# Splitting expert weights into parts: the wide columns' remainders from TensorE and ScalarE to VectorE, the narrow columns' over two places of the schedule

## The chip, the cores and the metric

The kernel runs on one core of a Trainium2 chip. The metric is the device time of one execution in microseconds (us); lower is better. The kernel before took 757.99 us (median of 3 runs, 756.27 to 758.96).

## The reference, cut to what matters

```python
x = L0_attn_base                                  # (16, 256, 256) bf16
x = x + layernorm(attn(layernorm(x)))             # 2 heads of 128
x = x + layernorm(ffn(layernorm(x)))
def ffn(x):                                       # 4096 tokens, 8 experts, top 2, width 688
    logits = xf @ router_w.T
    top_v, top_i = top_k(logits, 2)
    combine = sum(one_hot(top_i, 8) * softmax(top_v)[..., None], axis=1)
    g = einsum('th,efh->etf', xf, gate_w)         # fp32 weights
    u = einsum('th,efh->etf', xf, up_w)
    y = einsum('etf,ehf->eth', silu(g) * u, down_w)
    return einsum('te,eth->th', combine, y)
```

The expert weights are fp32. The kernel multiplies by them as sums of parts of a cheaper type: 960 "wide" columns of each weight chunk as two float32r parts, and 416 "narrow" columns as three bf16 parts. The first part is the weight rounded to the cheaper type; the second is the rounded remainder, weight minus first part; the third what is left of that.

## The kernel before, in words

Rounds. The program has 19 rounds (`ROUNDS`) of twelve positions p = 0 to 11. Every engine runs its own instruction stream in order, and all streams are laid out by the same rounds and positions, so an engine's order is fixed by the order of the code. In round i batch i goes through the first layernorm and the projections, batch i-1 through the softmax, batch i-2 through the output projection, the residual and the routing, and batch i-3 is dispatched to its experts. From round 6 (`FIRST_ROUND`) each round also runs four tiles of 128 dispatched tokens through the expert network; 19 more tiles follow, and then the tail with the last layernorm. Below, "stage of the splits" is rounds 0 to 5.

The splits. `SPLIT_AT` lists 16 places, counted in positions from the start (9 is round 0, p = 9; 13 is round 1, p = 1), one for each weight chunk of 128 x 1376 fp32. By rounds 0 to 5 there are 1, 4, 3, 3, 4 and 1 of them. GpSimd's DMAs (`cast_weights`, L460 and L462) write the rounded first parts of two chunks at a time into `gu_wide` and `gu_narrow`. SyncE's DMA (`load_weights`, L338) loads the unrounded chunk into one of two stages in `arena`. At a chunk's place TensorE computes the remainders (`weight_left`): for two blocks of 480 wide columns identity times the staged weight (L930) plus minus identity times the first part (L932), into banks 0 and 1, then the same for the narrow columns into bank 2 (L934, L935). ScalarE copies them out as the second parts (L690 wide, L692 narrow). One position later TensorE computes the narrow columns' third part in bank 2 again (`weight_last`: L941, L942, L943), which needs the second part that ScalarE has just written (`s_mid`), and ScalarE copies it out (L696).

What stands around the splits in each stream: on TensorE a position's splits come ahead of its attention part; on ScalarE behind it. The attention parts that are named below are L815 (output projection), L829 (scores), L868 and L875 (projections), L730 (transposes, of `work` before the projections and of `payload` before the routing), L887 (transposes of the softmax), L903 (its product with the values), L916 (router), L841 to L845 (places). VectorE begins every round with the layernorm of the new batch (L1016, L1018, L1023), and goes on through the output bias (L1070, p = 1), softmax maxima (L1028, L1030, p = 2), the residual sum (L1080, p = 4), softmax quotients (L1041 to L1045, p = 6), the expert input (L1023 into `payload`, p = 7), the copy of the transposes (L1243, p = 8), values (L1062, p = 9), the next batch's statistics (L1003, p = 10) and the routing (L1091 to L1107, p = 11).

SyncE issues its DMAs in order: the chunk loads, `load_x` (L333), the second load of a batch for the residual, `x_again` (L400, p = 2), and at the start of round 4 seventeen DMAs that write zeros to `expert_sum` (L378, L381). A chunk's load waits until `weight_last` of the chunk two before it is done. `arena` is reused for down weights and hidden activations from round 6, so round 6 waits for all splits.

```python
if p == 0 and i == FIRST_ROUND:
    sp.wait_ge(s_last, WEIGHT_CHUNKS)
```

Of the kernel before, what the change touches and what calls it, by code (L numbers as in the profile page):

```python
# [7 lines left out]
EXPERTS, FFN, TOP_K = 8, 688, 2  # L8
P = 128
# [13 lines left out]
PARTS = 3  # L23
# [17 lines left out]
HI_PAIRS = WEIGHT_CHUNKS // HI_CHUNKS  # L41
STAGES = 2
DOWN_SLOTS = 4
# [8 lines left out]
def build(nc, base, wqT, wkT, wvT, woT, bq, bk, bv, bo, routerT, gate_up, down, out):  # L52
# [9 lines left out]
    with ctx:  # L62
# [16 lines left out]
        hT = arena[:, gated_at + FFN:].rearrange("p (b q t) -> p b q t", b=2, q=2)  # L79
        stage = [arena[:, n * 2 * FFN:(n + 1) * 2 * FFN] for n in range(STAGES)]  # L80
        minus_wide = sb("minus_wide", [P, P], fp32r)
        minus_narrow = sb("minus_narrow", [P, P], bf16)
# [129 lines left out]
        ps_xrow = bank[2][:, 0:P].bitcast(bf16)  # L212
        ps_out = bank[4][:, 0:DIM]


# [31 lines left out]
        s_hi = [sem(f"s_hi{n}") for n in range(HI_PAIRS)]  # L247
        s_stage = [sem(f"s_stage{n}") for n in range(STAGES)]
        s_minus = sem("s_minus")
# [68 lines left out]

        def chunk_thirds(c):

            for k in range(2):
                yield k, gu_wide[:, 2 * c, THIRD_AT[k]:THIRD_AT[k + 1]], gu_wide[:, 2 * c + 1, THIRD_AT[k]:THIRD_AT[k + 1]]

        block = ctx.enter_context(nc.Block())
# [3 lines left out]
        def _(sp):  # L328
# [6 lines left out]
            def load_weights(c):  # L335
                if c >= STAGES:
                    sp.wait_ge(s_last_ps, c - STAGES + 1)
                sp.dma_start(stage[c % STAGES], gate_up[c]).then_inc(s_stage[c % STAGES], 16)  # L338

# [46 lines left out]
            def round_(i, par, m, pair):  # L386
                for p in range(12):
# [3 lines left out]
                    if p == 0 and i == FIRST_ROUND:  # L391
                        sp.wait_ge(s_last, WEIGHT_CHUNKS)
                    if p % 3 == 0 and p < 9 and runs_tiles(m):
                        load_rows(m, p // 3 + 1, chosen(0, par, p // 3 + 1))
                        load_down(m, p // 3, chosen(1, par, p // 3))
# [201 lines left out]
        def _(act):  # L597
            act.wait_ge(s_start, 3)
            act.activation(minus_wide[:, :], identf[:, :], ACT.Copy, scale=-1.0).then_inc(s_minus, 1)
            act.activation(minus_narrow[:, :], identf[:, :], ACT.Copy, scale=-1.0).then_inc(s_minus, 1)  # L600
# [22 lines left out]
            def weighted_out(m, n):  # L623
                j = GROUP * m + n
                act.wait_ge(s_down_used, 3 * j + 3)
                act.wait_ge(s_meta, j + 1)
                if isinstance(m, int) and m == 0:
                    act.wait_ge(s_zeroed, 16 * (ZERO_DMAS + 1))
                wait(act, s_scat[j % Y_SLOTS], 16 * (j // Y_SLOTS))
                act.activation(y_buf[:, j % Y_SLOTS, :], ps_out, ACT.Copy,  # L630
                               scale=meta[:, n, 1:2].bitcast(fp32)).then_inc(s_out, 1)

            def projection(i, dst, ps, n, raw, done):
# [10 lines left out]
            def round_(i, par, m, pair):  # L644
                for p in range(12):
# [41 lines left out]
                    if c is not None:  # L687
                        for k, _, rest in chunk_thirds(c):
                            act.wait_ge(s_left_ps, 3 * c + k + 1)
                            act.activation(rest, ps_gu[k][:, 0:2 * THIRDS[k]], ACT.Copy).then_inc(s_lo, 1)  # L690
                        act.wait_ge(s_left_ps, 3 * c + 3)
                        act.activation(gu_narrow[:, PARTS * c + 1, :], ps_gu[2][:, 0:NARROW], ACT.Copy).then_inc(s_mid, 1)  # L692
                    c = weight_chunk(i, p, 1)
                    if c is not None:
                        act.wait_ge(s_last_ps, c + 1)
                        act.activation(gu_narrow[:, PARTS * c + 2, :], ps_gu[2][:, 0:NARROW], ACT.Copy).then_inc(s_last, 1)  # L696
            rounds(act, round_)
# [23 lines left out]
        def _(pe):  # L721
# [199 lines left out]
            def weight_left(c):  # L921

                if c == 0:
                    pe.wait_ge(s_minus, 2)
                pe.wait_ge(s_stage[c % STAGES], 16 * (c // STAGES + 1))
                pe.wait_ge(s_hi[c // HI_CHUNKS], 32)
                for k, hi, _ in chunk_thirds(c):
                    w = 2 * THIRDS[k]
                    wait(pe, s_lo, 2 * c + k - 1)
                    pe.matmul(ps_gu[k][:, 0:w], identf[:, :], stage[c % STAGES][:, THIRD_AT[k]:THIRD_AT[k] + w],  # L930
                              start=True, stop=False)
                    pe.matmul(ps_gu[k][:, 0:w], minus_wide[:, :], hi, start=False, stop=True).then_inc(s_left_ps, 1)  # L932
                wait(pe, s_last, c)
                pe.matmul(ps_gu[2][:, 0:NARROW], identf[:, :], stage[c % STAGES][:, WIDE:], start=True, stop=False)  # L934
                pe.matmul(ps_gu[2][:, 0:NARROW], minus_narrow[:, :], gu_narrow[:, PARTS * c, :], start=False, stop=True  # L935
                          ).then_inc(s_left_ps, 1)

            def weight_last(c):

                pe.wait_ge(s_mid, c + 1)  # L940
                pe.matmul(ps_gu[2][:, 0:NARROW], identf[:, :], stage[c % STAGES][:, WIDE:], start=True, stop=False)  # L941
                pe.matmul(ps_gu[2][:, 0:NARROW], minus_narrow[:, :], gu_narrow[:, PARTS * c, :], start=False, stop=False)  # L942
                pe.matmul(ps_gu[2][:, 0:NARROW], minus_narrow[:, :], gu_narrow[:, PARTS * c + 1, :], start=False, stop=True  # L943
                          ).then_inc(s_last_ps, 1)

            def round_(i, par, m, pair):
                tiles = runs_tiles(m)
                if isinstance(m, int) and m == 0:
                    pe.wait_ge(s_last, WEIGHT_CHUNKS)
                    pe.wait_ge(s_sel, 2)  # L950
# [34 lines left out]
        def _(dve):  # L985
# [203 lines left out]
            def round_(i, par, m, pair):  # L1189
# [12 lines left out]
                for p in range(12):  # L1202
# [156 lines left out]
```

## Time and profile before

| | us |
|---|---|
| median of 3 runs (lowest to highest) | 757.99 (756.27 to 758.96) |
| profiled execution, whole | 757.74 |
| its span, first to last instruction | 756.0 |
| TensorE matmul busy | 615.4 (81%) |
| VectorE busy | 456.9 (60%) |
| ScalarE busy | 364.8 (48%) |

The whole time of the profiled execution is 1.74 us more than its span. Busy shares are averages over stages: rounds 0 to 5, the expert tiles from round 6 on, and the tail differ. A row of the timeline has the start, the duration, the engine, the line, the operation, what it writes and reads, how many were merged, and in square brackets how long the engine had been idle before and what released it ("issue" means that the profile shows no releaser, and where a DMA was waited for this can stand in its place).

### The profile page before, as it was taken

The numbers are of one execution on the slowest core, as the hardware profiler recorded it, in microseconds if no ns is written. First come the engines' busy times: TensorE is split into PE (matmuls) and PEld (weight loads), VectorE is DVE, ScalarE is ACT, GpSimd is POOL, SyncE is SP. The second block draws the span as 40 slices with busy tenths as digits, with TensorE's granted clock in tenths as the row PEclk, the third lists the DMA queues.
The fourth block names the chain that finished last, engine by engine and source line by source line (L and its number), as shares of the span: only waits on it lengthen the run. The fifth ranks groups of instructions, "written<-read, shape, count | busy, mean of one in ns | idle before, by whom it ended". The sixth has DMA issues, their size and how long they took to land. (4 is left out here: it accounts for less than half of the span.)

```text
span 756.0 us, 14564 instructions
## 1 busy us (share of the span) xinstructions
PE 615.4 (81%) x3550; PEld 455.9 (60%) x3550; DVE 456.9 (60%) x2075; ACT 364.8 (48%) x1037; POOL 279.7 (37%) x354
## 2 busy tenths in 40 slices
PE   3788677568989999899999989988898999999400
PEld 1344334246767677676777767766676777777300
DVE  2447744788787788878879788694651222222080
ACT  3455534435546464655646457453443344343261
POOL 4111403124352534435444353452455222222261
PEclk9999988769999999999999999999999999999955
DMA  8948583034655666666656666555656666666496
GB/s 241 285 136 250 175 315 106 14 110 117 151 133 138 146 155 145 139 156 147 153 139 154 154 144 154 139 149 126 149 150 139 156 160 158 156 157 154 98 290 122
DMA packets 80190, 118.30 MB, mean 156 GB/s; under 512 B 9568, under 2 KB 43488, under 8 KB 80112
## 3 DMA queue, kind: packets, MB, share of 16 engines
q1 hardware_dynamic: 57696, 85.24, 38.9%
q0 software_dynamic: 22416, 32.13, 22.6%
q8 instruction: 35, 0.57, 0.3%
q14 instruction: 43, 0.35, 0.2%
HBM read 92.16 MB, written 26.88 MB: 157 GB/s over the span
## 5 line engine op out<-in xcount | busy, mean ns | idle before, releaser
L779 PE MATMUL bank<-arena 128*128 128x256 f32 (+2 forms) x852 | 226.8, 389 | 0.9 <-ACT arena L621 0.9
L613 ACT ACTIVATE arena<-bank 128x240 f32<-128x240 f32 (+1 forms) x213 | 77.3, 363 | 243.6 <-PE bank L759 243.5
L759 PE MATMUL bank<-gu_wide,xT_buf 128*128 x568 | 168.6, 419 | 1.0 <-DVE xT_buf L1177 0.6
L779 PEld LDWEIGHTS bank<-arena 128*128 128x128 f32 (+2 forms) x852 | 147.3, 193 | 15.6 <-issue 2.1
L1186 DVE TENSOR_TENSOR arena<-arena,bank 128x240 f32<-128x240 f32 (+1 forms) x213 | 82.1, 387 | 107.3 <-ACT arena L613 106.4
L527 POOL DMA_INDIRECT expert_sum<-y_buf,meta x71 | 112.0, 1577 | 18.5 <-issue 10.0
L469 POOL TENSOR_TENSOR ln_std<-ln_var,half 128x2 bf16<-128x2 bf16 x48 | 34.3, 715 | 227.5 <-DVE ln_var L1011 227.5
L759 PEld LDWEIGHTS bank<-gu_wide,xT_buf 128*128 128x128 f32 x568 | 103.1, 190 | 13.9 <-issue 1.5
L767 PE MATMUL bank<-identf,arena 128*128 128x128 f32 (+2 forms) x426 | 82.2, 275 | 11.9 <-ACT arena L621 9.8
L759 PE MATMUL bank<-gu_narrow,xT_buf 128*128 x426 | 88.1, 343 | 0.0
L505 POOL TENSOR_TENSOR pace<-half 128x1 bf16<-128x1 bf16 x87 | 17.3, 199 | 181.3 <-ACT y_buf L630 141.9
L767 PEld LDWEIGHTS bank<-identf,arena 128*128 128x128 f32 (+2 forms) x426 | 56.2, 135 | 39.2 <-issue 14.7
L514 POOL DMA_INDIRECT dispatched<-payload,slot x64 | 64.6, 1009 | 17.4 <-issue 17.4
L1177 DVE CAST xT_buf<-bank 128x256 fp32r<-128x256 bf16 x71 | 30.0, 422 | 55.2 <-PE bank L739 54.8
L759 PEld LDWEIGHTS bank<-gu_narrow,xT_buf 128*128 128x128 bf16 x426 | 42.1, 99 | 34.2 <-issue 2.4
L619 ACT ACTIVATE arena<-bank 128x128 f32<-128x128 f32 x213 | 58.5, 274 | 2.4 <-PE bank L767 2.3
L621 ACT ACTIVATE arena<-bank 112x128 f32<-112x128 f32 (+1 forms) x213 | 59.3, 278 | 0.0
L630 ACT ACTIVATE y_buf<-bank,meta 128x256 f32<-128x256 f32 x71 | 33.9, 477 | 29.7 <-PE bank L779 26.8
L1003 DVE BATCH_NORM_STATS2 ln_stats<-work 128x6 f32<-128x256 bf16 x96 | 36.0, 416 | 6.2 <-DMA work<-in_base_dram 5.6
L739 PE MATMUL bank<-ident,tile_rows 128*128 128x128 bf16 x142 | 20.0, 223 | 23.9 <-issue 15.3
L941 PE MATMUL bank<-arena,identf 128*128 128x416 f32 x32 | 16.1, 585 | 27.7 <-ACT gu_narrow L692 27.7
L930 PE MATMUL bank<-arena,identf 128*128 128x480 f32 x64 | 37.6, 673 | 0.0
(172 smaller groups left out, 920.6 us busy)
## 6 DMA issues: line engine op xcount, KB each, us to landing
arena<-in_down_dram SPq DMA_DIRECT2D x213, 256.0 KB, 2.9
arena<-in_gate_up_dram SPq DMA_DIRECT2D x16, 688.0 KB, 4.7
gu_wide<-in_gate_up_dram POOLq DMA_DIRECT2D x8, 960.0 KB, 7.0
tile_rows<-dispatched SPq DMA_DIRECT2D x71, 65.0 KB
work<-in_base_dram SPq DMA_DIRECT2D x32, 128.0 KB, 2.7
out_dram<-work POOLq DMA_DIRECT2D x16, 256.0 KB
expert_sum<-y_buf SPq DMA_DIRECT2D x16, 256.0 KB, 4.5
gu_narrow<-expert_sum SPq DMA_DIRECT2D x8, 512.0 KB, 7.0
```

The lines of the kernel that those rows point to most:

```text
L469: pool.tensor_tensor(ln_std[:, which, :], ln_var[:, which, :], half[:, :], ALU.pow).then_inc(s_root[which], 1)
L514: pool.indirect_dma_start(out=dispatched, out_offset=bass.IndirectOffsetOnAxis(ap=slot[:, par, n:n + 1], axis=0), in_=payload[:, par * 4 + ...
L527: pool.indirect_dma_start(out=expert_sum, out_offset=bass.IndirectOffsetOnAxis(ap=meta[:, n, 0:1], axis=0), in_=y_buf[:, j % Y_SLOTS, :], ...
L613: act.activation(gated[k], ps_gu[k][:, 0:w], ACT.Silu).then_inc(s_gated, 1)
L619: act.activation(hT[:, K % 2, 0, :], ps_hT[:, 0:P], ACT.Copy)
L621: act.activation(hT[0:size, K % 2, 1, :], ps_hT[0:size, P:2 * P], ACT.Copy).then_inc(s_hT, 1)
L759: last = pe.matmul(ps_gu[k][:, 0:w], x[:, n % 2, q // parts], weights.rearrange("p a n -> p (a n)"), start=(q == 0), stop=(q == CHUNKS * p ...
L767: last = pe.transpose(ps_hT[0:size, q * P:(q + 1) * P], gated[k][:, q * P:q * P + size], identf[:, :])
L779: last = pe.matmul(ps_out, hT[0:size, K % 2, q, :], down_w[0:size, K % DOWN_SLOTS, q * DIM:(q + 1) * DIM], start=(k == 0 and q == 0), stop ...
L930: pe.matmul(ps_gu[k][:, 0:w], identf[:, :], stage[c % STAGES][:, THIRD_AT[k]:THIRD_AT[k] + w], start=True, stop=False)
L1003: ins = dve.bn_stats(ln_stats[:, which, t, :], src[:, t, :])
L1186: dve.tensor_tensor(gated[k], gated[k], ps_gu[k][:, w:2 * w], ALU.mult).then_inc(s_h, 1)
```

## The change

VectorE forms the wide columns' second part with one subtraction of 128 x 960 elements for each chunk, staged weight minus first part, from SBUF to SBUF, at the end of the chunk's position in its stream. TensorE's four wide matmul steps and ScalarE's two wide copies are gone, with `minus_wide`. The narrow columns keep their matmuls: the second part goes to bank 0 at the chunk's place, and the third to bank 1 at the place of the next chunk, ahead of that chunk's second part (the last chunk's third part two positions after its place). The stages are apart: two for wide columns, released by VectorE's subtraction (`s_lo`), and three for narrow ones, released by `weight_last` (`s_last_ps`). Each chunk is loaded by two DMAs, narrow first, with a wait each. Round 6 waits for `s_lo` as well.

```diff
-STAGES = 2
+STAGES, NARROW_STAGES = 2, 3
...
+        ps_left, ps_last = bank[0], bank[1]
...
             def load_weights(c):
-                if c >= STAGES:
-                    sp.wait_ge(s_last_ps, c - STAGES + 1)
-                sp.dma_start(stage[c % STAGES], gate_up[c]).then_inc(s_stage[c % STAGES], 16)
+                wait(sp, s_last_ps, c - NARROW_STAGES + 1)
+                sp.dma_start(stage_narrow[c % NARROW_STAGES], gate_up[c, :, WIDE:]
+                             ).then_inc(s_stage_narrow[c % NARROW_STAGES], 16)
+                wait(sp, s_lo, c - STAGES + 1)
+                sp.dma_start(stage_wide[c % STAGES], gate_up[c, :, 0:WIDE]).then_inc(s_stage_wide[c % STAGES], 16)
...
+            def weight_last(c):
+                act.wait_ge(s_last_ps, c + 1)
+                act.activation(gu_narrow[:, PARTS * c + 2, :], ps_last[:, 0:NARROW], ACT.Copy).then_inc(s_last, 1)
...
                     if c is not None:
-                        for k, _, rest in chunk_thirds(c):
-                            act.wait_ge(s_left_ps, 3 * c + k + 1)
-                            act.activation(rest, ps_gu[k][:, 0:2 * THIRDS[k]], ACT.Copy).then_inc(s_lo, 1)
-                        act.wait_ge(s_left_ps, 3 * c + 3)
-                        act.activation(gu_narrow[:, PARTS * c + 1, :], ps_gu[2][:, 0:NARROW], ACT.Copy).then_inc(s_mid, 1)
-                    c = weight_chunk(i, p, 1)
-                    if c is not None:
-                        act.wait_ge(s_last_ps, c + 1)
-                        act.activation(gu_narrow[:, PARTS * c + 2, :], ps_gu[2][:, 0:NARROW], ACT.Copy).then_inc(s_last, 1)
+                        act.wait_ge(s_left_ps, c + 1)
+                        act.activation(gu_narrow[:, PARTS * c + 1, :], ps_left[:, 0:NARROW], ACT.Copy).then_inc(s_mid, 1)
+                        if c > 0:
+                            weight_last(c - 1)
+                    if weight_chunk(i, p, 2) == WEIGHT_CHUNKS - 1:
+                        weight_last(WEIGHT_CHUNKS - 1)
...
             def weight_left(c):
...
-                for k, hi, _ in chunk_thirds(c):
-                    w = 2 * THIRDS[k]
-                    wait(pe, s_lo, 2 * c + k - 1)
-                    pe.matmul(ps_gu[k][:, 0:w], identf[:, :], stage[c % STAGES][:, THIRD_AT[k]:THIRD_AT[k] + w],
-                              start=True, stop=False)
-                    pe.matmul(ps_gu[k][:, 0:w], minus_wide[:, :], hi, start=False, stop=True).then_inc(s_left_ps, 1)
+                wait(pe, s_mid, c)
+                pe.matmul(ps_left[:, 0:NARROW], identf[:, :], stage_narrow[c % NARROW_STAGES], start=True, stop=False)
+                pe.matmul(ps_left[:, 0:NARROW], minus_narrow[:, :], gu_narrow[:, PARTS * c, :], start=False, stop=True
+                          ).then_inc(s_left_ps, 1)
...
                 for p in range(12):
                     n, k = p // 3, p % 3
-                    c = weight_chunk(i, p, 1)
-                    if c is not None:
-                        weight_last(c)
                     c = weight_chunk(i, p, 0)
                     if c is not None:
+                        if c > 0:
+                            weight_last(c - 1)
                         weight_left(c)
+                    if weight_chunk(i, p, 2) == WEIGHT_CHUNKS - 1:
+                        weight_last(WEIGHT_CHUNKS - 1)
...
+                    c = weight_chunk(i, p, 0)
+                    if c is not None:
+                        dve.wait_ge(s_stage_wide[c % STAGES], 16 * (c // STAGES + 1))
+                        dve.wait_ge(s_hi[c // HI_CHUNKS], 32)
+                        dve.tensor_tensor(gu_wide[:, 2 * c + 1, :], stage_wide[c % STAGES],
+                                          gu_wide[:, 2 * c, :].bitcast(fp32), ALU.subtract).then_inc(s_lo, 1)
```

TensorE at the start of round 2, before (L815 is the output projection, L829 the scores, L930 to L935 one chunk's `weight_left`, L941 and what follows its `weight_last`):

```order
L815 MATMUL bank5<-attn_w,work 128x256 x4
L829 MATMUL bank6<-work 128x256 x2
L829 MATMUL bank7<-work 128x256 x2
L930 MATMUL bank0<-arena,identf 128x480
L932 MATMUL bank0<-gu_wide,minus_wide 128x480
L930 MATMUL bank1<-arena,identf 128x480
L932 MATMUL bank1<-gu_wide,minus_wide 128x480
L934 MATMUL bank2<-arena,identf 128x416
L935 MATMUL bank2<-gu_narrow,minus_narrow 128x416
L730 MATMUL bank5<-ident,work 128x128 x4
L941 MATMUL bank2<-arena,identf 128x416
```

The same place now, where line numbers of this code are one higher (L816 is L815 before), `weight_last` is L937 to L939 and `weight_left` L929 and L930:

```order
L816 MATMUL bank5<-attn_w,work 128x256 x4
L830 MATMUL bank6<-work 128x256 x2
L830 MATMUL bank7<-work 128x256 x2
L937 MATMUL bank1<-arena,identf 128x416
L938 MATMUL bank1<-gu_narrow,minus_narrow 128x416
L939 MATMUL bank1<-gu_narrow,minus_narrow 128x416
L929 MATMUL bank0<-arena,identf 128x416
L930 MATMUL bank0<-gu_narrow,minus_narrow 128x416
L731 MATMUL bank5<-ident,work 128x128 x4
L869 MATMUL bank6<-work,attn_w 128x256 x4
```

The four wide steps are gone, and the third part that stands here is the previous chunk's; nothing of a split is left between the transposes L731 and the projection L869.

VectorE in round 3 around position 8, before (quotients, expert input, copy of the transposes, values):

```order
L1045 TENSOR_SCALAR work<-work,sm_inv 128x256 x4
L1016 RECIPROCAL ln_inv<-ln_std 128x2
L1018 TENSOR_SCALAR work<-work,ln_mean 128x256 x2
L1023 TENSOR_SCALAR payload<-work,ln_inv 128x256 x4
L1243 COPY work<-bank 128x1024
L1062 TENSOR_TENSOR work<-work,row_bias 128x512
L1065 TENSOR_SCALAR work<-work 128x512
```

The same place now (line numbers here are two lower, L1261 is the subtraction):

```order
L1043 TENSOR_SCALAR work<-work,sm_inv 128x256 x4
L1014 RECIPROCAL ln_inv<-ln_std 128x2
L1016 TENSOR_SCALAR work<-work,ln_mean 128x256 x2
L1021 TENSOR_SCALAR payload<-work,ln_inv 128x256 x4
L1241 COPY work<-bank 128x1024
L1261 TENSOR_TENSOR gu_wide<-arena,gu_wide 128x960
L1060 TENSOR_TENSOR work<-work,row_bias 128x512
L1063 TENSOR_SCALAR work<-work 128x512
```

The subtraction stands in VectorE's one stream, between two steps of the attention.

SyncE's DMAs at the start of round 4, before (L378 and L381 are the zeros, L333 `load_x`, L400 `x_again`):

```order
L378 DMA expert_sum<-y_buf 128x512 x15
L381 DMA expert_sum<-y_buf 128x256
L338 DMA arena<-in_gate_up_dram 128x1376 [waits s_last_ps]
L333 DMA work<-in_base_dram 128x2x256 [waits s_xn]
L400 DMA work<-in_base_dram 128x2x256 [waits s_x1]
```

And now (L335 loads the narrow columns, L338 the wide ones):

```order
L378 DMA expert_sum<-y_buf 128x512 x15
L381 DMA expert_sum<-y_buf 128x256
L335 DMA arena<-in_gate_up_dram 128x416 [waits s_last_ps]
L338 DMA arena<-in_gate_up_dram 128x960 [waits s_lo]
L331 DMA work<-in_base_dram 128x2x256 [waits s_xn]
L401 DMA work<-in_base_dram 128x2x256 [waits s_x1]
```

The order of the transfers is kept; the chunk's load is two DMAs, the second of which waits for VectorE.

## Rows read from the trace of the kernel before

**Rows 1.** Busy time by round (rounds 1 to 5, then the rest), columns in its heading
```profile
core 0: us, PE busy (x) PEld busy (x) DVE busy (x) ACT busy (x) POOL busy (x), PEclk, DMA share, GB/s
...
23.31:45.24 21.93, 16.30 (x68) 9.06 (x67) 8.90 (x28) 10.72 (x22) 3.48 (x5) 0.92 0.72 214
45.24:72.03 26.79, 21.19 (x109) 12.16 (x108) 16.99 (x72) 16.44 (x32) 5.78 (x8) 1.00 0.74 215
72.03:98.89 26.86, 20.25 (x101) 11.24 (x100) 18.05 (x84) 13.64 (x28) 8.69 (x11) 0.94 0.59 173
98.89:135.63 36.74, 27.43 (x112) 14.87 (x111) 18.10 (x85) 15.07 (x31) 7.07 (x9) 0.81 0.58 202
135.63:161.33 25.70, 10.20 (x68) 5.75 (x66) 21.05 (x106) 10.91 (x20) 7.06 (x9) 0.61 0.14 37
161.33:756.00 594.67, 509.91 (x3066) 397.22 (x3066) 368.46 (x1683) 289.53 (x889) 237.51 (x276) 0.95 0.62 149
```

**Rows 2.** TensorE's waits from 0 to 170 us: total, times, longest
```profile
PE bank L941 <- ACT gu_narrow L692: 27.7, 16, 3.0
```

**Rows 3.** Timeline of TensorE, one chunk in round 3
```profile
72.15 0.97 PE L930 MATMUL bank<-arena,identf 128*128 128x480 f32 x2
...
74.19 0.86 PE L934 MATMUL bank<-arena,identf 128*128 128x416 f32 x2
...
75.07 0.38 PE L829 MATMUL bank<-work 128*128 128x256 bf16 x2
...
77.53 0.96 PE L941 MATMUL bank<-arena,identf 128*128 128x416 f32 x2 [2.08 <-ACT gu_narrow L692]
...
78.69 0.17 PE L841 MATMUL bank<-mask,before 128*128 128x8 bf16 x1
```

**Rows 4.** VectorE's groups by shape, 0 to 180 us: count, busy us, mean ns
```profile
L1003 DVE BATCH_NORM_STATS2 ln_stats<-work 128x6 f32<-128x256 bf16 x34 | 12.8, 417 | 5.9 <-DMA work<-in_base_dram 5.6
...
L1080 DVE TENSOR_TENSOR work<-work 128x512 bf16<-128x512 bf16 x5 | 2.1, 426 | 8.7 <-issue 8.6
...
L1186 DVE TENSOR_TENSOR arena<-arena,bank 128x240 f32<-128x240 f32 x4 | 1.6, 401 | 1.4 <-ACT arena L613 1.4
...
L1186 DVE TENSOR_TENSOR arena<-arena,bank 128x208 f32<-128x208 f32 x2 | 0.7, 368 | 0.0
```

**Rows 5.** VectorE's waits in round 1
```profile
DVE sm_total L1041 <- ACT work L665: 2.3, 1, 2.3
```

**Rows 6.** VectorE's waits in round 4
```profile
DVE logits L1091 <- PE bank L916: 5.9, 1, 5.9
DVE work L1080 <- issue: 4.9, 1, 4.9
...
DVE work L1028 <- ACT work L655: 2.6, 1, 2.6
```

**Rows 7.** VectorE's waits in round 5
```profile
DVE work L1028 <- ACT work L655: 1.9, 1, 1.9
DVE work L1070 <- ACT work L651: 0.9, 1, 0.9
```

**Rows 8.** Timeline of SyncE's DMA issues, around the start of round 4
```profile
95.92 11.54 SPq L378 DMA_DIRECT2D expert_sum<-y_buf  x16
...
109.38 0.50 SPq L400 DMA_DIRECT2D work<-in_base_dram  x1
```

**Rows 9.** Timeline of VectorE, three steps of rounds 3 and 4
```profile
84.40 0.43 DVE L1080 TENSOR_TENSOR work<-work 128x512 bf16<-128x512 bf16 x1 [3.73 <-issue]
...
101.00 0.43 DVE L1070 TENSOR_TENSOR work<-work,row_bias 128x512 bf16<-128x512 bf16 x1 [0.91 <-ACT work L651]
...
114.74 0.43 DVE L1080 TENSOR_TENSOR work<-work 128x512 bf16<-128x512 bf16 x1 [4.87 <-issue]
```

**Rows 10.** Timeline of a `weight_last` of round 4 at the lower clock
```profile
113.58 1.52 PE L941 MATMUL bank<-arena,identf 128*128 128x416 f32 x2 [2.02 <-ACT gu_narrow L692]
...
115.58 1.87 PE L868 MATMUL bank<-work,attn_w 128*128 128x256 bf16 x8
```

More of the change, by code:

```diff
@@ L79, in build @@
         hT = arena[:, gated_at + FFN:].rearrange("p (b q t) -> p b q t", b=2, q=2)
-        stage = [arena[:, n * 2 * FFN:(n + 1) * 2 * FFN] for n in range(STAGES)]
-        minus_wide = sb("minus_wide", [P, P], fp32r)
+        stage_wide = [arena[:, n * WIDE:(n + 1) * WIDE] for n in range(STAGES)]
+        stage_narrow = [arena[:, STAGES * WIDE + n * NARROW:STAGES * WIDE + (n + 1) * NARROW]
+                        for n in range(NARROW_STAGES)]
         minus_narrow = sb("minus_narrow", [P, P], bf16)
@@ L247, in build @@
         s_hi = [sem(f"s_hi{n}") for n in range(HI_PAIRS)]
-        s_stage = [sem(f"s_stage{n}") for n in range(STAGES)]
+        s_stage_wide = [sem(f"s_stage_wide{n}") for n in range(STAGES)]
+        s_stage_narrow = [sem(f"s_stage_narrow{n}") for n in range(NARROW_STAGES)]
         s_minus = sem("s_minus")
@@ L317, in weight_chunk @@
             return SPLIT_AT.index(at) if at in SPLIT_AT else None
-        def chunk_thirds(c):
-            for k in range(2):
-                yield k, gu_wide[:, 2 * c, THIRD_AT[k]:THIRD_AT[k + 1]], gu_wide[:, 2 * c + 1, THIRD_AT[k]:THIRD_AT[k + 1]]
         block = ctx.enter_context(nc.Block())
@@ L392, in round_ @@
                         sp.wait_ge(s_last, WEIGHT_CHUNKS)
+                        sp.wait_ge(s_lo, WEIGHT_CHUNKS)
                     if p % 3 == 0 and p < 9 and runs_tiles(m):
@@ L598, in _ @@
             act.wait_ge(s_start, 3)
-            act.activation(minus_wide[:, :], identf[:, :], ACT.Copy, scale=-1.0).then_inc(s_minus, 1)
             act.activation(minus_narrow[:, :], identf[:, :], ACT.Copy, scale=-1.0).then_inc(s_minus, 1)
@@ L923, in weight_left @@
                 if c == 0:
-                    pe.wait_ge(s_minus, 2)
-                pe.wait_ge(s_stage[c % STAGES], 16 * (c // STAGES + 1))
+                    pe.wait_ge(s_minus, 1)
+                pe.wait_ge(s_stage_narrow[c % NARROW_STAGES], 16 * (c // NARROW_STAGES + 1))
                 pe.wait_ge(s_hi[c // HI_CHUNKS], 32)
-                for k, hi, _ in chunk_thirds(c):
-                    w = 2 * THIRDS[k]
-                    wait(pe, s_lo, 2 * c + k - 1)
-                    pe.matmul(ps_gu[k][:, 0:w], identf[:, :], stage[c % STAGES][:, THIRD_AT[k]:THIRD_AT[k] + w],
-                              start=True, stop=False)
-                    pe.matmul(ps_gu[k][:, 0:w], minus_wide[:, :], hi, start=False, stop=True).then_inc(s_left_ps, 1)
-                wait(pe, s_last, c)
-                pe.matmul(ps_gu[2][:, 0:NARROW], identf[:, :], stage[c % STAGES][:, WIDE:], start=True, stop=False)
-                pe.matmul(ps_gu[2][:, 0:NARROW], minus_narrow[:, :], gu_narrow[:, PARTS * c, :], start=False, stop=True
+                wait(pe, s_mid, c)
+                pe.matmul(ps_left[:, 0:NARROW], identf[:, :], stage_narrow[c % NARROW_STAGES], start=True, stop=False)
+                pe.matmul(ps_left[:, 0:NARROW], minus_narrow[:, :], gu_narrow[:, PARTS * c, :], start=False, stop=True
                           ).then_inc(s_left_ps, 1)
@@ L940, in weight_last @@
                 pe.wait_ge(s_mid, c + 1)
-                pe.matmul(ps_gu[2][:, 0:NARROW], identf[:, :], stage[c % STAGES][:, WIDE:], start=True, stop=False)
-                pe.matmul(ps_gu[2][:, 0:NARROW], minus_narrow[:, :], gu_narrow[:, PARTS * c, :], start=False, stop=False)
-                pe.matmul(ps_gu[2][:, 0:NARROW], minus_narrow[:, :], gu_narrow[:, PARTS * c + 1, :], start=False, stop=True
+                wait(pe, s_last, c)
+                pe.matmul(ps_last[:, 0:NARROW], identf[:, :], stage_narrow[c % NARROW_STAGES], start=True, stop=False)
+                pe.matmul(ps_last[:, 0:NARROW], minus_narrow[:, :], gu_narrow[:, PARTS * c, :], start=False, stop=False)
+                pe.matmul(ps_last[:, 0:NARROW], minus_narrow[:, :], gu_narrow[:, PARTS * c + 1, :], start=False, stop=True
                           ).then_inc(s_last_ps, 1)
@@ L949, in round_ @@
                     pe.wait_ge(s_last, WEIGHT_CHUNKS)
+                    pe.wait_ge(s_lo, WEIGHT_CHUNKS)
                     pe.wait_ge(s_sel, 2)
```

## The prediction

> **What bounds the kernel now.** I read the busy time by round first, because the change touches rounds 0 to 5 only [rows 1]. Its first five lines are rounds 1 to 5, cut where VectorE begins each (the first L1016); the last is all that follows. The reader is to see that rounds 1 to 5 take 161.33 - 23.31 = 138.0 us, that TensorE is busy for 16.30 of 21.93 us in round 1 and about three quarters of rounds 2 to 4, and that in round 5, which has a single chunk left, it is busy for 10.20 of 25.70 us while VectorE is busy for 21.05.
>
> The waits come next. TensorE waits 27.7 us, 16 times, for ScalarE's copy of the narrow second part [rows 2]. In rounds 1 to 4 TensorE's busy time is 16.30 + 21.19 + 20.25 + 27.43 = 85.2 us; with nearly all of the 27.7 us that is about 110 of the 112.3 us from 23.31 to 135.63. So there TensorE's stream, with a stop at every chunk, sets the pace, and everything else waits for it. In round 5 it is VectorE: busy time 21.05, waits 1.9 + 0.9 [rows 7], and the remaining 1.85 us are small gaps between dependent instructions.
>
> From 161.33 on TensorE is busy for 509.91 of 594.67 us [rows 1], without splits. The change has nothing there, so what rounds 0 to 5 lose or gain should reach the end unchanged.
>
> **What the change removes.** One chunk shows it [rows 3]: the wide steps run from 72.15 to 74.19, 2.04 us; `weight_left`'s narrow part from 74.19 to 75.07, 0.88 us; L941 has waited 2.08 us by 77.53, and `weight_last` takes until 78.69, 1.16 us. The change takes the 2.04 us away and moves `weight_last` one chunk later, when the copy it needs is long written. For 16 chunks that is 16 x 2.04 = 32.6 us and up to 27.7 us on TensorE, some 60 us. ScalarE's wide copies go too; ScalarE is busy for at most 16.44 of 26.79 us in these rounds [rows 1], so I count nothing for them. What TensorE keeps in round 3 is 20.25 - 3 x 2.04 = 14.1 us of work: no longer the pace.
>
> **What is late next: VectorE.** It gets 16 subtractions of 128 x 960 fp32. No row shows one. Nearest is the fp32 product with one operand in PSUM [rows 4]: 401 ns for 240 columns, 368 for 208, so 33 / 32 = 1.03 ns a column and 401 + 720 x 1.03 = 1143 ns for 960. The other product-like row, 128 x 512 bf16 from SBUF, takes 426 ns, in proportion 426 x 960 / 512 = 800 ns. The slowest streaming row for its columns is L1003, 417 ns for 256, in proportion 1560 ns. I take 1.15 us, with 0.80 and 1.56 as ends, because the fp32 row has the data type of the change.
>
> The Trainium skill ("VectorE: DVE Perf Modes", section "The perf-mode tier table") bears on the choice between these two rows: tensor_tensor runs on 16-bit data at twice the rate of fp32, which stays at one element a cycle, 2293 ns for 2048. By the bf16 row the sum would come out 15 x 0.35 = 5 us lower, by this rule it stays; no row here shows the instruction itself.
>
> Now each round as VectorE's own time: its busy time, its small gaps (round 5's 1.85 us for 106 instructions, scaled by count), the subtractions, and the waits that stay.
>
> Round 0: its subtraction stands ahead of a wait for the next batch, which is part of the 5.6 us that L1003 waits for loads [rows 4]; no cost.
>
> Round 1, four chunks: 8.90 + 0.5 + 4 x 1.15, and the 2.3 us for ScalarE's exponentials [rows 5], is 16.3 us. The DMA engines were 0.72 busy in 21.93 us [rows 1]; the same bytes in 16.3 us need 0.97. I take 17.2 (0.92), between 16.3 and the old 21.9: 4.7 us less.
>
> Round 2, three chunks: 16.99 + 1.26 + 3.45 = 21.7. To it comes the wait for the router (L1091). In round 4 it was 5.9 us [rows 6], with a chunk's wide steps and stop in the way; without these 2.04 + 2.1 us and behind 1.15 us more of VectorE's work about 0.6 is left, at full clock. In round 5 there is none. Since TensorE will be idle more and its clock lower at times, I take 1.2, from 0 to 3. So 22.9: 3.9 less.
>
> Round 3, three chunks: 18.05 + 1.47 + 3.45 + 1.2 = 24.2. `x_again` is now behind the load of a chunk, which waits for the round's first subtraction. That ends an estimated 4.5 us into the round, so `x_again` goes out at about 5.2 and lands 114.74 - 109.38 = 5.4 later [rows 8, 9], at 10.6. VectorE was ready for it at 84.40 - 3.73 - 72.03 = 8.6 [rows 9] and is 1.15 later now, 9.8. Wait 0.8, round 25.0: 1.9 less.
>
> Round 4, four chunks: 18.10 + 1.48 + 4.6 + 1.2 = 25.4. `x_again` stands behind the seventeen zero writes: it landed 114.74 - 95.92 = 18.8 us after their first issue [rows 8, 9]. That issue came 3.0 us ahead of the round; it will follow round 3's subtraction at position 8, an estimated 5 us ahead (3 to 7), so `x_again` lands 13.8 us into the round. VectorE was ready at 114.74 - 4.87 - 98.89 = 11.0, of which 2.6 and 0.9 were waits for the splits [rows 6, 9]; with two subtractions instead it is 9.8. Wait 4.0, where 4.9 stood. Round 29.4: 7.3 less. The largest gain is here, since all three of TensorE's burdens (four chunks, their stops, a low clock) met in this round.
>
> Round 5, one chunk: 21.05 + 1.85 + 1.15, and 1.0 of the old 2.8 us of waits, is 25.05: 0.65 less.
>
> Sum: 4.7 + 3.9 + 1.9 + 7.3 + 0.65 = 18.45 us. The profiled execution took 757.74 us, its span 756.0 and 1.74 around it, which stay. 757.74 - 18.45 = 739.3. The median of the runs is 757.99, 0.25 above, which is nothing here.
>
> Added waits: VectorE now waits for the wide stage and the first part; behind it stands the whole attention, and TensorE with it. The wide stage is reloaded after the subtraction two chunks earlier, a time of two chunks, at least 8 us in round 1 and more later, so I count it in round 1 only. SyncE's wait for `s_lo` has `load_x` and `x_again` behind it, counted in rounds 3 and 4.
>
> **Rivals.**
> *The clock halves TensorE's links.* Round 5, with TensorE at 10.20 of 25.70 us, ran at a granted clock of 0.61; round 2, at 21.19 of 26.79, at 1.00 [rows 1]. Rounds 2 to 4 will lie between. At the lower of the two levels (1.2 of 2.4 GHz) a `weight_last` takes 115.58 - 113.58 = 2.00 us [rows 10] against 1.16, so a chunk 3.5 against 2.04, and with its transposes and products the router comes some 2.3 us later in rounds 2 to 4: 739.3 + 6.9 = 746. For it: the idle time that the change leaves. Against it: a TensorE that is slower is also busier.
> The Trainium skill ("TensorE: Matmul & The Clock Gate", section "HAM oscillation") states the mechanism: gaps in the feed throttle the clock, and the work after each gap starts slow. By this rule the time is 746, by round 2's row 739; round 5's row agrees with it.
> *The loads hold.* Round 1 keeps most of its length because its chunks can't come faster, and the zeros start no earlier: 4.7 + 3 us of the gain go, 747. For it: DMA 0.97 busy would be needed. Against: 0.72 includes loads that round 1 doesn't need.
> *Nothing of the waits stays.* VectorE runs through, 16.3 + 21.7 + 23.0 + 24.2 + 24.05 = 109.2 us for 138.0: 729.
> *The gain does not come through.* The start of round 6 or the stage behind it is set by something that isn't moved: 757.7. Against: VectorE's own stream leads up to 161.33.
> *VectorE pays more than TensorE saves, and the kernel is slower.* The subtraction has two fp32 operands in SBUF while loads write there, and stands in the stream that paces the rounds. From 1.15 + 18.45 / 15 = 2.4 us on, the gain is gone; at 2.6 us the time is 739.3 + 15 x 1.45 = 761. Against: 2.6 us would be 2.7 ns a column, where the slowest row shows 1.63.
>
> **How the numbers follow.** Forecast 0.55; clock 0.14; loads 0.08; no waits 0.13; gain lost 0.04; slower 0.06. Faster is the sum of the first four, 0.90, same 0.04, slower 0.06, where 0.3% (2.3 us) is about what a measurement of this kernel can tell from no change. The range, 729 to 749, reaches from the case without waits to the clock and the loads with 2 us of the subtraction's upper end (15 x 0.41 = 6 us); it leaves out the last two cases and the far ends.
>
> **What the profile after would show.** The subtraction at about 1.15 us, 16 times. No wait of TensorE for ScalarE's narrow copies. Round starts at about 23.3, 40.5, 63.4, 88.4, 117.8 and 142.9. In round 4 a wait of 4 us at L1080's place. A granted clock below 1.00 in rounds 2 to 4. The forecast is wrong if round 1 keeps its 21.9 us, if the subtraction is over 1.6 us, or if the expert tiles take other than 594.7 us.

## The result, and the profile after

The changed kernel took 733.07 us, median of 4 runs (732.66 to 735.5), where the kernel before took 757.13 beside it (753.39 to 758.96, 4 runs): a ratio of 0.9695, 95% interval 0.9651 to 0.9739. Ratios, here and below, leave disturbed runs out; medians and spans of runs do not. The prediction was 739.3 with a range of 729 to 749. The profiled execution after took 733.25 us, its span 731.4.

Busy time by round of the kernel after, cut at the same instruction as [rows 1] (VectorE's first instruction of a round, now L1014); the last line is all behind round 5:

```profile
core 0: us, PE busy (x) PEld busy (x) DVE busy (x) ACT busy (x) POOL busy (x), PEclk, DMA share, GB/s
27.53:44.04 16.51, 13.37 (x59) 7.52 (x60) 12.90 (x32) 8.89 (x18) 4.30 (x5) 0.79 0.97 293
44.04:67.08 23.04, 14.11 (x76) 7.96 (x74) 19.79 (x74) 10.50 (x21) 6.59 (x8) 0.78 0.84 242
67.08:90.75 23.67, 12.73 (x79) 7.23 (x78) 21.16 (x87) 9.03 (x19) 9.93 (x11) 0.78 0.65 182
90.75:119.72 28.97, 15.59 (x84) 8.38 (x82) 21.96 (x88) 11.02 (x23) 7.18 (x9) 0.76 0.70 244
119.72:143.62 23.90, 8.71 (x69) 5.44 (x67) 22.03 (x107) 10.28 (x19) 7.16 (x9) 0.72 0.15 40
143.62:731.40 587.78, 506.24 (x3066) 395.87 (x3066) 368.54 (x1683) 289.48 (x889) 237.12 (x276) 0.96 0.64 151
```

Rounds 1 to 5 take 116.1 us instead of 138.0. In rounds 2, 3 and 5 VectorE is busy for 86 to 92% of the round, and TensorE for 36 to 61%: the pace has passed from one to the other. Round 1 took 16.51 us with the DMA engines 0.97 busy, the share that the prediction had worked out for a round of 16.3 us. Two other lines of the table weren't forecast: round 1 begins at 27.53, not 23.31, and what is behind round 5 takes 587.78 us, not 594.67.

The subtraction, all 16 of them, by its line (minimum, median and maximum in ns; first and last start):

```profile
L1261 DVE TENSOR_TENSOR gu_wide<-arena,gu_wide x16: 1142/1151/1158, 21.1 to 120.8; 128x960 fp32r<-128x960 f32 x16
```

VectorE's waits from 27.53 to 143.6 us (total, times, longest), which answer to [rows 5 to 7], and the one of TensorE's that answers to [rows 2]:

```profile
DVE work L1078 <- issue: 5.4, 1, 5.4
DVE logits L1089 <- PE bank L917: 3.9, 3, 2.2
DVE gu_wide L1261 <- DMA arena<-in_gate_up_dram: 1.8, 1, 1.8
DVE ln_inv L1014 <- POOL ln_std L470: 1.6, 2, 0.9
```

```profile
PE bank L888 <- DVE work L1043: 27.8, 5, 7.2
...
PE bank L937 <- ACT gu_narrow L635: 3.8, 5, 1.6
```

TensorE's stops for the narrow copies have shrunk from 27.7 us to 3.8, and now it waits 27.8 us for VectorE. What is left of the stops is of another kind: L635 copies out the third part of the chunk before, so TensorE waits there for bank 1 to come free and not for a second part. VectorE itself waits for the router (3.9 us in rounds 2 to 4), once, in round 4, for the residual sum's second operand (L1078, 5.4 us), and once, in round 1, for a chunk's wide columns (L1261, 1.8 us).

### The profile page after: what moved, and what is told of

The parts are those of the page before. It is cut to its first block and busy times, and to the rows that moved or that the text cites. A ratio compares the mean times of both kernels' runs of the same rounds, so it can differ in the third digit from the quotient of the medians.

```text
span 731.4 us, 14404 instructions
## 1 busy us (share of the span) xinstructions
PE 580.6 (79%) x3454; PEld 437.2 (60%) x3454; DVE 472.9 (65%) x2091; ACT 347.3 (47%) x1004; POOL 282.4 (39%) x354
## 5 line engine op out<-in xcount | busy, mean ns | idle before, releaser
L470 POOL TENSOR_TENSOR ln_std<-ln_var,half 128x2 bf16<-128x2 bf16 x48 | 37.0, 771 | 201.3 <-DVE ln_var L1009 201.1
L888 PE MATMUL bank<-ident,work 128*128 128x128 bf16 x128 | 11.6, 243 | 31.0 <-DVE work L1043 30.9
L740 PEld LDWEIGHTS bank<-ident,tile_rows 128*128 128x128 bf16 x142 | 12.1, 98 | 37.8 <-issue 23.9
```

Of the source, the lines that this page charges most:

```text
L470: pool.tensor_tensor(ln_std[:, which, :], ln_var[:, which, :], half[:, :], ALU.pow).then_inc(s_root[which], 1)
```

## The experiments

**Both kernels once more.** No edit: how much of the table above is the change, and how much is one execution?

> The kernel before, profiled once more. Round 6 begins 17.7 us earlier with the change (143.62 against 161.33 us), but the whole execution is 24.5 us shorter: 6.9 us come from the expert tiles and the tail, whose code is the same. Theory C1: these are single stops of TensorE for a tile's rows, after which the granted clock falls or does not, and they differ from one execution to the next. Then this profile has round 6 at 161 us within 1 us, and a stage behind it that differs from the 594.7 us seen before, by 1 to 7 us. Theory C2: the length belongs to the kernel. Then it is 594.7 within 0.7 us again.

> The changed kernel, profiled once more. C1: round 6 at 143.6 us within 1 us, and behind it a stage that differs from the 587.8 us seen first, between 586 and 595. C2: 587.8 within 0.7 us again.

758.82 and 733.61 us. First and last two lines of the same table, for the kernel before again and for the kernel after again:

```profile
26.73:48.90 22.17, 16.54 (x69) 9.27 (x68) 8.90 (x28) 10.85 (x23) 3.47 (x5) 0.92 0.70 210
...
140.99:168.19 27.20, 11.59 (x71) 6.49 (x69) 21.05 (x105) 10.91 (x20) 7.07 (x9) 0.63 0.14 35
168.19:757.10 588.91, 504.93 (x3066) 395.25 (x3066) 368.65 (x1683) 289.20 (x889) 237.29 (x276) 0.96 0.62 151
```

```profile
140.84:731.80 590.96, 507.10 (x3066) 396.29 (x3066) 368.73 (x1683) 290.22 (x889) 237.66 (x276) 0.95 0.61 150
```

The kernel before, too, can start round 1 at 26.73 and need 588.91 us behind round 5. So neither the late start nor the short stage behind round 5 has to be the change's. Round 6 begins at 168.19 and 140.84 us and not, as expected, within 1 us of 161 and 143.6: what is ahead of it varies as well. The start hangs on when batch 1 lands. VectorE's two statistics on it, in the kernel before, before again, after, and after a third time:

```profile
21.02 0.75 DVE L1003 BATCH_NORM_STATS2 ln_stats<-work 128x6 f32<-128x256 bf16 x2 [2.48 <-DMA work<-in_base_dram]
```

```profile
24.43 0.75 DVE L1003 BATCH_NORM_STATS2 ln_stats<-work 128x6 f32<-128x256 bf16 x2 [5.14 <-DMA work<-in_base_dram]
```

```profile
25.24 0.75 DVE L1001 BATCH_NORM_STATS2 ln_stats<-work 128x6 f32<-128x256 bf16 x2 [2.98 <-DMA work<-in_base_dram]
```

```profile
21.60 0.75 DVE L1001 BATCH_NORM_STATS2 ln_stats<-work 128x6 f32<-128x256 bf16 x2 [2.08 <-DMA work<-in_base_dram]
```

Its load was issued at 7.33, 8.55, 10.03 and 9.89, so it was there 11.7 to 15.9 us later, behind the first chunks' loads, with either kernel.

**A third execution of the kernel after**, beside the last two experiments:

> The changed kernel once more, on the same chip as the next two, for comparison: 732 to 736 us, round 1 to round 6 in 113 to 117 us.

729.21 us (725.07 to 732.22, 6 runs), ratio 0.9638, 0.9599 to 0.9677, on another chip, and below the 732 to 736 expected. Its rounds 1 to 5 take 116.0, round 1 starts at 23.89. Over these executions the change is worth 138.0 and 141.5 before against 116.1, 114.2 and 116.0 after: about 24 us of rounds 1 to 5, as much as the medians differ (757.13 - 733.07 = 24.06).

**Is VectorE the pace?** The subtraction is issued twice:

```diff
+    ALU.subtract).then_inc(s_dup, 1)
+ dve.wait_ge(s_dup, c + 1)
+ dve.tensor_tensor(gu_wide[:, 2 * c + 1, :], stage_wide[c % STAGES],
      gu_wide[:, 2 * c, :].bitcast(fp32), ALU.subtract).then_inc(s_lo, 1)
```

> The changed kernel with each of VectorE's 16 subtractions done twice, one behind the other (same result). Theory A: VectorE's stream is what paces rounds 1 to 5. Then the 15 more subtractions of rounds 1 to 5, 1.15 us and some 0.1 us of semaphore each, cost nearly all their time, less what fits into its waits (about 5 us in round 4, 4 us at the router): 9 to 19 us longer than the changed kernel, 742 to 752 us. Theory B: TensorE, at its lower clock, still paces the rounds and VectorE has room. Then it costs under 4 us, 733 to 737 us.

744.59 us (740.91 to 746.32), ratio 0.984, 0.9754 to 0.9926. The sum over its rounds 1 to 5, and VectorE's waits in them:

```profile
sum 128.12, PE 65.65 PEld 36.67 DVE 114.55 ACT 49.50 POOL 36.12; mean PE 13.13 PEld 7.33 DVE 22.91 ACT 9.90 POOL 7.22
```

```profile
DVE work L1078 <- issue: 6.3, 2, 3.7
DVE logits L1089 <- PE bank L917: 0.6, 1, 0.6
```

Rounds 1 to 5 took 128.1 us, 12 to 14 more than in the kernel after. VectorE was busy for 114.55 us in them, 16.7 more than the 97.84 of the table above, and stood idle for 4.7 us less. Of that the router's wait gave 3.3 (3.9 to 0.6) and round 1's wait for the load 1.8, which is gone, while the wait for `x_again` grew from 5.4 to 6.3. So work added to VectorE first fills its waits, and the rest, 12.0 us, lengthens the rounds; the medians differ by 11.5 (744.59 - 733.07).

**Or TensorE's links?** TensorE gets back about the work that the change took from it, as two products per chunk whose result nobody uses:

```diff
+ for k in range(2):
+     pe.matmul(bank[2][:, 0:WIDE // 2], identf[:, :],
+               gu_wide[:, 2 * c, k * (WIDE // 2):(k + 1) * (WIDE // 2)].bitcast(fp32),
+               start=True, stop=True)
  wait(pe, s_mid, c)
```

> The changed kernel with two more fp32 matmuls of 480 columns on TensorE for each chunk, ahead of the narrow second part, whose result nobody uses: some 0.9 us each at the upper clock, 26 to 30 us in all 16 chunks. Theory A: VectorE paces, TensorE has room, and is even granted the upper clock more often. Then it costs 0 to 6 us (at the router and at the scores of a round), 733 to 739 us. Theory B: TensorE paces. Then it costs 20 us or more, 753 us or more.

741.44 us (739.11 to 744.45), ratio 0.9821, 0.9738 to 0.9905: some 8 us more than the kernel after. The added products by their line (busy us, mean ns), and VectorE's waits (here L1092 is the router's, L1081 the residual sum's, and L1071 a wait for ScalarE):

```profile
L929 PE MATMUL bank<-gu_wide,identf 128*128 128x480 f32 x64 | 32.9, 643 | 0.0
```

```profile
DVE logits L1092 <- PE bank L917: 7.7, 2, 4.1
DVE work L1081 <- issue: 6.2, 2, 5.0
DVE work L1071 <- ACT work L655: 3.2, 3, 1.5
```

32.9 us of TensorE's time cost 8 us. That misses Theory A's 0 to 6 as well as Theory B's 20. TensorE isn't the pace, but it isn't free: the cost comes where VectorE waits for it. The router's wait grew from 3.9 to 7.7 us; the wait for ScalarE, whose input TensorE makes, from nothing to 3.2, and the wait for `x_again` from 5.4 to 6.2, of which 5.0 now lie in round 3.

**The wide half alone.** The kernel before, with the subtraction in place of the wide steps; the narrow part stays as it was:

```diff
- for k, hi, _ in chunk_thirds(c):
-     ...
-     pe.matmul(ps_gu[k][:, 0:w], minus_wide[:, :], hi, start=False, stop=True).then_inc(s_left_ps, 1)
+ dve.tensor_tensor(gu_wide[:, 2 * c + 1, :], stage[c % STAGES][:, 0:WIDE],
+                   gu_wide[:, 2 * c, :].bitcast(fp32), ALU.subtract).then_inc(s_lo, 1)
```

> The kernel before with one half of the change: VectorE forms the wide second parts, one subtraction of 960 columns a chunk, and TensorE's and ScalarE's wide steps go; the narrow parts stay in one bank, one position apart, with TensorE's stop, and a chunk has one stage, released by both. Theory A (rounds end at the later of TensorE's stream and VectorE's): the stop of up to 2 us at each chunk stays on TensorE, but 33 us of its work are gone, so about 105 us of TensorE's stream stand against VectorE's 115: 4 to 10 us longer than the changed kernel, 737 to 744 us. Theory B (the stop alone was the cost): 750 us or more. Theory C (the wide work alone was the cost): 733 to 736 us.

737.04 us (733.96 to 740.1) beside 759.83 of before: ratio 0.9705, 0.9655 to 0.9755, which can't be told from the whole change's 0.9695. Rounds 1 to 5 took 117.3 us; by these and the ratio, Theory A's 4 to 10 us more than the kernel after did not come. And yet TensorE's stops of [rows 2] are there, all 16, with 19.6 of the 27.7 us, and 6.6 us more stand at the second part's first product (L925), which waits for the copy of the third part of the chunk before (L693):

```profile
PE bank L932 <- ACT gu_narrow L689: 19.6, 16, 3.2
...
PE bank L925 <- ACT gu_narrow L693: 6.6, 7, 2.2
```

They lie beside VectorE's work. Stops on an engine that no longer sets the pace cost nothing here that these times can tell.

**The narrow half alone.** The kernel after, with the wide part back on TensorE and ScalarE, over two banks:

```diff
+ for k in range(2):
+     wait(pe, s_lo, 2 * c + k - 1)
+     pe.matmul(ps_wide[k][:, 0:HALF], identf[:, :], stage_wide[c % STAGES][:, k * HALF:(k + 1) * HALF],
+               start=True, stop=False)
+     pe.matmul(ps_wide[k][:, 0:HALF], minus_wide[:, :], gu_wide[:, 2 * c, k * HALF:(k + 1) * HALF],
+               start=False, stop=True).then_inc(s_left_ps, 1)
...
- dve.tensor_tensor(gu_wide[:, 2 * c + 1, :], stage_wide[c % STAGES],
-                   gu_wide[:, 2 * c, :].bitcast(fp32), ALU.subtract).then_inc(s_lo, 1)
```

> The changed kernel with its other half alone: narrow parts over two places and two banks and the stages apart, but the wide second parts on TensorE (banks 2 and 3) and ScalarE as before, no subtraction on VectorE. Theory A: TensorE keeps the 33 us of wide work and loses the stops, VectorE loses 17 us of subtractions; TensorE's stream is then about 113 us for rounds 1 to 5, VectorE's about 99 and its waits: 735 to 744 us. Theory B (the stop alone was the cost): 730 to 734 us, no more than the changed kernel. Theory C (the wide work alone): 750 us or more.

752.45 us (750.45 to 759.93, 10 runs), ratio 0.9927, 0.9887 to 0.9967; Theory A's 735 to 744 is missed. What the third part's first product (L952) waited for, and then VectorE's waits (L1104 the router's, L1083 one for ScalarE):

```profile
PE bank L952 <- ACT gu_narrow L639: 12.5, 10, 2.6
```

```profile
DVE work L1083 <- ACT work L659: 12.7, 3, 5.6
DVE logits L1104 <- PE bank L925: 10.9, 3, 4.3
DVE work L1093 <- issue: 9.4, 2, 4.9
```

With the wide copies on ScalarE the two places don't end the stops: ten are left, 12.5 us, in which TensorE waits for a ScalarE that comes late with the copy of the chunk before (L639). Alone the narrow half is worth 5 us, the wide half 22, both together 23 to 24.

**The last big wait, taken away.** The seventeen zero writes go behind round 5's work instead of ahead of round 4's `x_again`:

```diff
- if p == 0 and i == 4:
+ if p == 3 and i == 5:
      zero_sums()
```

> The changed kernel with the seventeen zero writes issued in round 5, position 3, behind that round's x_again, and not at the start of round 4. Theory A: the wait of 4.7 to 5.4 us at round 4's residual sum is x_again behind these writes: it goes, and with nothing else late there the kernel gains 3 to 5.5 us, 728 to 731 us. Rival: VectorE then meets another wait (the chunk's load, the router) or the first tile's rows come later behind the zeros in round 5, and the gain is under 2 us.

727.74 us (725.13 to 730.5), ratio 0.9567, 0.9512 to 0.9622. Rounds 4 and 5:

```profile
87.67:111.10 23.43, 14.16 (x84) 8.06 (x82) 21.98 (x89) 10.83 (x23) 7.21 (x9) 0.85 0.43 124
111.10:134.76 23.66, 8.61 (x69) 5.35 (x67) 21.96 (x106) 10.29 (x19) 7.19 (x9) 0.71 0.64 223
```

Round 4 falls from 28.97 to 23.43 us and round 5, with the zeros in it, keeps its length. The wait of 5.4 us at L1078 is gone, with nothing in its place. The ratio's interval lies below the kernel after's first one (0.9651 to 0.9739) and overlaps that of its third execution (0.9599 to 0.9677).

**Batch 1 loaded first**, ahead of the first chunks:

```diff
+ load_x(1)
  for c in range(STAGES):
...
- if p == 1 and has(i, -1):
+ if p == 1 and i > 0 and has(i, -1):
```

> The changed kernel with the load of batch 1 issued ahead of the first two chunks' loads. In the profiles VectorE waits some 3 us for that batch at the end of round 0, and round 1 begins at 23.3 to 27.5 us in four profiles of both kernels. Theory A (this load behind 1.4 MB of weights sets round 0's end): round 1 begins at 20 to 22 us; but its chunks wait for weights that come no sooner (DMA engines 0.97 busy in round 1), so it is longer: 0 to 4 us gained in all, 729 to 734 us. Theory D (round 0's end is set by something else): no difference, within 1.5 us.

735.31 us (730.2 to 738.78), ratio 0.9684, 0.963 to 0.9739. Round 1 starts at 21.25, earlier than in any execution above, but the time can't be told from the kernel after.

**Both edits together**, and both on the wide half alone:

> The changed kernel with both moves: batch 1 loaded ahead of the first chunks, and the zero writes in round 5. Theory A: the two waits (round 0's end; 4.7 to 5.4 us at round 4's residual sum) are at different places and add: round 1 begins at about 21 us, rounds 1 to 5 take about 111 us, and the kernel is 6 to 9 us shorter than the changed kernel beside it. Theory D: the first move gives nothing, because round 1 then waits for its chunks: 4 to 6 us shorter.

> The wide half of the change alone (VectorE's subtraction; narrow parts in one bank one position apart, one stage a chunk), with both moves. Theory A (the narrow half gives nothing, since its stop on TensorE lies beside VectorE's stream, which paces): within 2 us of the kernel with both moves. Theory F (the narrow half was only hidden by the wait for x_again in round 4): 3 to 8 us longer than that.

With both, 722.82 us (720.81 to 725.52, 6 runs), ratio 0.9569, 0.9529 to 0.961, and 6.4 us below the kernel after beside it: the fastest here. By the ratio it is no faster than the later zeros alone (0.9567), so the earlier load of batch 1 brings nothing that can be told in this pair either, and Theories A (6 to 9 us) and D (4 to 6) can't be told apart: the gain is 6.4 us by the medians and some 5 by the ratios. The wide half with both has a ratio of 0.9611 (0.9552 to 0.967) and a wide spread: its seven runs go from 725.38 to 741.74 us. Round 4 and VectorE's waits of its profile (732.22 us):

```profile
89.58:118.63 29.05, 21.80 (x94) 11.02 (x92) 22.25 (x88) 11.38 (x24) 7.08 (x9) 0.67 0.32 100
```

```profile
DVE work L1236 <- PE bank L885: 7.4, 2, 3.7
DVE work L1063 <- ACT work L652: 3.5, 2, 3.3
```

There TensorE, with its stops and at a granted clock of 0.67 in round 4, is waited for again (L1236, 3.7 us in round 1 and 3.7 in round 4). That would fit a narrow half that is worth something once the `x_again` wait no longer covers round 4 (Theory F). It isn't shown: the ratios differ by 0.0042, some 3 us, their intervals overlap, and the fastest run without the narrow half (725.38) lies among those with it (720.81 to 725.52).

## Why the prediction was near, and where it failed

Its main step held: TensorE gave up the pace, VectorE took it, and round by round the time is VectorE's own stream with the waits that stay. The doubled subtraction shows that it is so. Which waits stay it had in part wrong, and their sum came out near by luck: 12.6 us in the forecast, some 13.5 in the profiled execution. In us:

| | forecast | after | again | third |
|---|---|---|---|---|
| round 1 starts | 23.31 | 27.53 | 26.63 | 23.89 |
| round 1 | 17.2 | 16.51 | 16.52 | 17.02 |
| round 2 | 22.9 | 23.04 | 21.97 | 23.04 |
| round 3 | 25.0 | 23.67 | 24.25 | 23.27 |
| round 4 | 29.4 | 28.97 | 27.79 | 28.71 |
| round 5 | 25.05 | 23.90 | 23.68 | 23.95 |
| behind round 5 | 594.67 | 587.78 | 590.96 | 590.52 |

The miss against the profiled execution, 733.25 - 739.3 = -6.05 us, is -3.46 in rounds 1 to 5, +4.22 ahead of them, -6.89 behind, and 0.1 around the span. That the start and the stage behind, 4.22 and -6.89, nearly cancel is the chance of two executions. By steps:

- *Stage behind unchanged at 594.67; round 0 at no cost.* This base failed, and with it the stated test of the forecast. The stage wasn't touched, but one execution isn't its length: the profile before was the longest of the 13 here, which go from 587.7 to 595.1 (measured from the first expert tile). Likewise the old rounds 1 to 5: 138.0 in the execution read, 141.5 in the next. So the saving of 18.45 us, against some 24 measured, was short for two reasons: the new rounds came out 4.1 us shorter than forecast (115.4 on average of three), and the length they were set against was 1.75 below the average of its two.
- *Subtraction 1.15 us.* Measured 1.151, so the row with the fp32 type was the right one: 1.20 ns a column, where the bf16 row has 0.83. The Trainium skill's rule ("VectorE: DVE Perf Modes", "The perf-mode tier table"), fp32 at one element a cycle and no faster, agrees with these 16 rows. But what a subtraction adds to VectorE's stream is less than it lasts. VectorE's busy time in rounds 1 to 5 rose from 83.09 to 97.84 us, 14.75 for 15 subtractions, 0.98 each; against 15 x 1.15 that is 2.5 us of the 3.46. One in round 3 begins at 70.27, before the instruction ahead of it has ended (70.36), and the next begins at 71.33, before it has ended itself (71.42):

```profile
70.19 0.17 DVE L1009 TENSOR_SCALAR ln_var<-ln_mv 128x2 bf16<-128x2 bf16 x1
70.27 1.15 DVE L1261 TENSOR_TENSOR gu_wide<-arena,gu_wide 128x960 fp32r<-128x960 f32 x1
71.33 0.42 DVE L1026 TENSOR_SCALAR work<-work 128x1024 bf16<-128x1024 bf16 x1
```

- *Round 1: 2.3 us for ScalarE's exponentials stay, and 0.9 for the loads.* The round's length was near, but by luck. The second subtraction stands where VectorE had waited for the exponentials, and that wait is gone. In its place VectorE waited 1.8, 1.8 and 2.3 us in the three executions for the wide columns of the round's third chunk. In the profiled execution their load was issued at 30.16, 9.0 us before the subtraction that needs them, with the DMA engines 0.97 busy in the round:

```profile
32.22 1.15 DVE L1261 TENSOR_TENSOR gu_wide<-arena,gu_wide 128x960 fp32r<-128x960 f32 x1
...
39.17 1.16 DVE L1261 TENSOR_TENSOR gu_wide<-arena,gu_wide 128x960 fp32r<-128x960 f32 x1 [1.79 <-DMA arena<-in_gate_up_dram]
```

- *Router's wait 1.2 us in each of rounds 2 to 4.* 3.9, 3.1 and 3.5 us in all in the three executions, where 3.6 was taken.
- *`x_again`, round 3: 0.8 us.* Nothing. It was issued at 71.82 and needed at 75.57, 8.49 us into the round (forecast 9.8), and was there, less than 3.75 us after its issue where 5.4 was taken from round 4's row.
- *`x_again`, round 4: 4.0 us.* 5.39, 4.74 and 5.1: the zeros' issue began 90.75 - 87.29 = 3.5 us ahead of the round, not 5, and it landed some 18.3 us behind that (18.8 in the sum).
- *Round 5: 1.0 us of the old waits stays.* None did.
- *No wait of TensorE for ScalarE's narrow copies.* 3.8 us, five times, for bank 1.
- *TensorE's stops of 27.7 us.* They were real, and the prediction counted them as part of what TensorE loses; but that they go is worth little: the wide half alone brings as much, within what its runs can tell, with 19.6 us of them still there.

Of the rivals, the clock's is the instructive one. Its premise came true: the granted clock in rounds 2 to 4 is 0.76 to 0.78, where it was 1.00, 0.94 and 0.81. The Trainium skill's rule ("TensorE: Matmul & The Clock Gate", "HAM oscillation"), that gaps in the feed bring the clock down, agrees with these rows. One row of another kernel is higher: the wide half alone ran its round 2 at 1.00, with TensorE busy for 14.89 of 23.46 us. The rival's price, 7 us of router waits on top, did not come: they were 3.1 to 3.9 us in all, as most of what TensorE does there at the lower clock lies beside VectorE's work. They grew to 7.7 us only when TensorE had more to do, in the experiment with 32.9 us of added products. The loads did not keep round 1 at its old length, but they held VectorE for 1.8 to 2.3 us in it. Of the case without waits a part came: the waits taken for rounds 3 (`x_again`) and 5 went, those of the router and of round 4 stayed.

What is not settled: why the stage behind round 5 takes 588 in one execution and 595 in the next. One stretch of it shows the form of it, 10 us at the same place of the expert tiles, of before and of after, with the first transposes there:

```profile
220.00:230.00 10.00, 8.26 (x50) 6.11 (x49) 5.52 (x32) 2.85 (x11) 3.24 (x5) 0.83 0.47 112
```

```profile
222.08 0.27 PE L739 MATMUL bank<-ident,tile_rows 128*128 128x128 bf16 x2 [1.74 <-issue]
```

```profile
202.00:212.00 10.00, 9.00 (x64) 7.41 (x64) 6.67 (x36) 3.98 (x15) 4.28 (x5) 1.00 0.64 146
```

```profile
203.07 0.27 PE L740 MATMUL bank<-ident,tile_rows 128*128 128x128 bf16 x2 [1.00 <-issue]
```

Where TensorE had waited longer for its rows, the granted clock was 0.83, not 1.00, and fewer products were done. That a late load is the cause was only argued; no run here changed it.

## What to carry to other kernels

When work goes from the engine that paces a stage to another one, add up the second engine's stream, instruction by instruction, with the waits that stay in it; the first engine's stops were then worth nothing here that the runs could tell, and the next gain was in the second engine's longest wait (5 us behind the zero writes). Work that is put into the second engine's stream can also fill a wait that stands there, as in round 1, so go through the waits one by one once more with the new work in place. Take the lengths of the stages from two executions or more, and give the range their spread: the one profile read here was 1.75 us below the average of two in rounds 1 to 5, and had the longest of 13 stages behind them, 7 us above the shortest.

## What the runs showed that was not expected

When a load landed went with what stood ahead of it. `x_again`, the same 128 x 512 of bf16, in round 3: in the kernel after it was issued 0.1 us ahead of GpSimd's next load, in the kernel with two subtractions 1.1 us behind it. GpSimd's and SyncE's issue and VectorE's use, of after and then of the other:

```profile
71.82 0.43 SPq L401 DMA_DIRECT2D work<-in_base_dram  x1
...
71.93 0.73 POOL L461 DMA_DIRECT2D gu_wide<-in_gate_up_dram  x1
...
75.57 0.43 DVE L1078 TENSOR_TENSOR work<-work 128x512 bf16<-128x512 bf16 x1
```

```profile
75.20 0.73 POOL L461 DMA_DIRECT2D gu_wide<-in_gate_up_dram  x1
...
76.28 0.43 SPq L401 DMA_DIRECT2D work<-in_base_dram  x1
...
83.60 0.43 DVE L1078 TENSOR_TENSOR work<-work 128x512 bf16<-128x512 bf16 x1 [3.66 <-issue]
```

Under 3.75 us in the first, 7.3 in the second: with 1.2 us of difference in order on two queues went 3.6 us of landing, and a wait where there had been none. Round 3 of the other profiles fits, but for one. In eight of the 13 `x_again` was issued about 0.1 us ahead of GpSimd's load, and VectorE did not wait for it; in four it was issued 1.1 to 3.2 us behind, and VectorE waited for it until 5.1 to 7.4 us after the issue. In the kernel with two more products it was issued 0.1 us ahead, but its issue took 1.47 us and not 0.43, and VectorE had it 8.65 us later. No run changed this order alone. And a granted clock of 0.76 to 0.78 over three rounds, which a reader of the table would take for a loss, cost no more there than the 3.9 us that VectorE waited for the router, since another engine set the pace.
